# Third attention of a fused block: scores from padded key rows in 64-row matmuls, weighing in 32-row matmuls, keys packed by GpSimd and turned behind the output product

## The edit

The scores use one 64-row matmul per head and batch instead of one 128-row matmul per pair of heads and batch. ScalarE writes the keys with a gap at both ends of each batch row (`kp3`), so VectorE only fills in the condition's key. GpSimd packs `kp3` into `kpl` for the key turns, and no longer spreads the probabilities. The weighing reads `PTc` itself with 32-row matmuls in two rounds, with a wait between them. TensorE's order becomes weighing, scores, output product, key turns; ScalarE's order follows it, and the exponential of tiles 0 to 7 stays behind the key copies.

```diff
-            def diag3(t):
-                pool.wait_ge(c_ptc, t + 1)
-                pool.tensor_tensor(PTd, PTc.rearrange("p (h o q) -> p h o q", h=H3, o=1).broadcast_to([P, H3, 2, L]),
-                                   cs("jm2").rearrange("p (o i u) -> p o i u", o=1, u=1).broadcast_to([P, H3, 2, L]), ALU.mult).then_inc(c_ptd, 1)
+            def pack3(t):
+                pool.wait_ge(c_ks, 2 * t + 2)
+                if t >= 1:
+                    pool.wait_ge(c_t, t)
+                pool.tensor_copy(kpl.rearrange("p c (j n) -> p c j n", j=J), kp3[:, :, :, 1:L + 1]).then_inc(c_pk, 1)
...
             def tile3(t, pieces=()):      # GpSimd
-                if t >= 1:
-                    diag3(t - 1)
                 if t < T:
+                    pack3(t)
                     shift3(t)
...
             def weigh3(t):
-                pe.wait_ge(c_ptd, t + 1)
+                pe.wait_ge(c_ptc, t + 1)
...
-                for f in range(2):
+                for i in range(2):
+                    if i:
+                        pe.wait_ge(c_pj, 2 * t + 1)
                     for h in range(H3):
-                        o = 64 * (h % 2)
-                        ins = mm(PS[o:o + 64, 4 + f, (h // 2) * 64:(h // 2 + 1) * 64], kt3[64 * f:64 * f + 64, 64 * h:64 * h + 64],
-                                 PTd[64 * f:64 * f + 64, h].rearrange("p i q -> p (i q)"), start=True, stop=True)
-                ins.then_inc(c_pv, 1)
+                        for f in range(2):
+                            j = 2 * i + f
+                            r = slice(32 * j, 32 * j + 32)
+                            o, at = 64 * (h % 2), i * 256 + (h // 2) * L
+                            ins = mm(PS[o:o + 64, 4 + f, at:at + L], kt3[r, 64 * h:64 * h + 64], PTc[r, h * L:(h + 1) * L], start=True, stop=True)
+                    ins.then_inc(c_pj, 1)

             def keys3(t):                 # TensorE
-                pe.wait_ge(c_ks, 2 * t + 2)
+                pe.wait_ge(c_pk, t + 1)
...
             def scores3(t):
                 pe.wait_ge(c_kx, t + 1)
+                pe.wait_ge(c_ks, 2 * t + 2)
...
                     for j in range(J):
-                        ins = mm(PS[32 * j:32 * j + 32, 2 + c // 4, (c % 4) * 68:(c % 4 + 1) * 68], qs[:, c, 32 * j:32 * j + 32],
-                                 kx3[:, c, j].rearrange("p h k -> p (h k)"), start=True, stop=True)
+                        for i in range(2):
+                            r = slice(64 * i, 64 * i + 64)
+                            ins = mm(PS[32 * j:32 * j + 32, 2 + i, c * K3:(c + 1) * K3], qs[r, c, 32 * j:32 * j + 32], kp3[r, c, j, :], start=True, stop=True)
...
             def tile3(t, pieces=()):      # TensorE
                     weigh3(t - 1)
                 if t < T:
+                    scores3(t)
+                if t >= 1:
+                    output3(t - 1)
+                if t < T:
                     keys3(t)
-                    scores3(t)
-                if t >= 1:
-                    output3(t - 1)
...
             def tile3(t, pieces=()):      # ScalarE
                 if t < T:
                     if t >= 1:
-                        act.wait_ge(c_kx, t)
-                    project3s(t, kpl, "bk3", c_k, c_ks)
+                        act.wait_ge(c_s, t)
+                        act.wait_ge(c_pk, t)
+                    project3s(t, kp3[:, :, :, 1:L + 1], "bk3", c_k, c_ks)
                 if t >= 1:
                     weighed3(t - 1)
+                if t >= 1:
+                    out3(t - 1)
                 if t < T:
                     keys3s(t)
                 if t < TH:
                     softexp3(t)
-                if t >= 1:
-                    out3(t - 1)
...
             def keys3(t):                 # VectorE
-                dve.wait_ge(c_ks, 2 * t + 2)
...
-                for f in range(2):
-                    o = slice(64 * f, 64 * f + 64)
-                    dve.tensor_copy(kx3[o, :, :, f, 0], ak3[o, :].rearrange("p (c b) -> p c b", c=C3)[:, :, J * t:J * t + J])
-                    ins = dve.tensor_copy(kx3[o, :, :, f, 1:L + 1], kpl[o].rearrange("p c (j n) -> p c j n", j=J))
-                ins.then_inc(c_kx, 1)
+                dve.tensor_copy(kp3[:, :, :, 0], ak3[:, :].rearrange("p (c b) -> p c b", c=C3)[:, :, J * t:J * t + J]).then_inc(c_kx, 1)
```

More of the change, by code:

```diff
@@ L176, in program @@
         qs = ar(0, 1024).rearrange("p (c n) -> p c n", c=C3)
-        kpl = ar(1024, 1024).rearrange("p (c n) -> p c n", c=C3)
-        kx3 = ar(2048, 2176).rearrange("p (c j h k) -> p c j h k", c=C3, j=J, h=2)
+        kp3 = ar(1024, C3 * J * K3).rearrange("p (c j k) -> p c j k", c=C3, j=J)
+        kpl = ar(2112, 1024).rearrange("p (c n) -> p c n", c=C3)
         kt3 = ar(4224, 1024)
@@ L183, in program @@
         PTc = ar(6848, 512)
-        PTd = ar(7360, 1024).rearrange("p (h i q) -> p h i q", h=H3, i=2)
         aT3 = ar(8384, 1024).rearrange("p (c n) -> p c n", c=C3)
@@ L236, in program @@
              "mixp mix osq ors on utm").split())
-        (c_q, c_qs, c_k, c_ks, c_kx, c_t, c_ts, c_s, c_s1, c_mx, c_s3, c_p, c_pn, c_ptc, c_pie, c_ptd, c_pit, c_pits, c_pv, c_at,
+        (c_q, c_qs, c_k, c_ks, c_pk, c_kx, c_t, c_ts, c_s, c_s1, c_mx, c_s3, c_p, c_pn, c_ptc, c_pie, c_pit, c_pits, c_pj, c_at,
          c_y, c_ys, c_yt, c_ytm, c_lg, c_zero) = (sem(f"c_{n}") for n in (
-             "q qs k ks kx t ts s s1 mx s3 p pn ptc pie ptd pit pits pv at y ys yt ytm lg zero").split())
+             "q qs k ks pk kx t ts s s1 mx s3 p pn ptc pie pit pits pj at y ys yt ytm lg zero").split())
         (d_ex, d_exps, d_oh, d_cum, d_slot, d_sc, d_xt, d_xts, d_f1, d_f1s, d_f2, d_ye, d_yt, d_yts, d_x1t, d_x1s, d_out, d_fin,
@@ L468, in zero3 @@
                 pool.wait_ge(a_s, T)
-                pool.memset(kx3, 0.0).then_inc(c_zero, 1)
+                pool.memset(kp3, 0.0).then_inc(c_zero, 1)
                 pool.memset(EZ[:, :, 0:D], 0.0).then_inc(d_zt, 1)
@@ L476, in shift3 @@
                 pool.tensor_tensor(Sc, Sc, mx3.rearrange("p (h o) -> p h o", o=1).broadcast_to([P, H3, K3]), ALU.subtract).then_inc(c_s3, 1)
-            def diag3(t):
-                pool.wait_ge(c_ptc, t + 1)
+            def pack3(t):
+                pool.wait_ge(c_ks, 2 * t + 2)
                 if t >= 1:
-                    pool.wait_ge(c_pv, t)
-                pool.tensor_tensor(PTd, PTc.rearrange("p (h o q) -> p h o q", h=H3, o=1).broadcast_to([P, H3, 2, L]),
-                                   cs("jm2").rearrange("p (o i u) -> p o i u", o=1, u=1).broadcast_to([P, H3, 2, L]), ALU.mult).then_inc(c_ptd, 1)
+                    pool.wait_ge(c_t, t)
+                pool.tensor_copy(kpl.rearrange("p c (j n) -> p c j n", j=J), kp3[:, :, :, 1:L + 1]).then_inc(c_pk, 1)
             def tile3(t, pieces=()):
-                if t >= 1:
-                    diag3(t - 1)
                 if t < T:
+                    pack3(t)
                     shift3(t)
@@ L850, in tile3 @@
                 if t < T:
-                    keys3(t)
                     scores3(t)
@@ L854, in tile3 @@
                     output3(t - 1)
+                if t < T:
+                    keys3(t)
                 for piece in pieces:
@@ L1114, in project3s @@
                         act.wait_ge(ready, 2 * t + 1 + c // 4)
-                    ins = A(dst[:, c, :], PS[:, c // 4, (c % 4) * P:(c % 4 + 1) * P], ACT.Identity, bias=wt(bias, c, c + 1))
+                    ins = A(dst[:, c], PS[:, c // 4, (c % 4) * P:(c % 4 + 1) * P].rearrange("p (j n) -> p j n", j=J), ACT.Identity, bias=wt(bias, c, c + 1))
                     if c % 4 == 3:
@@ L1134, in weighed3 @@
             def weighed3(t):
-                act.wait_ge(c_pv, t + 1)
+                act.wait_ge(c_pj, 2 * t + 2)
+                a4 = aT3.rearrange("p c (i f q) -> p f i c q", i=2, f=2)
                 for f in range(2):
-                    A(aT3[:, :, 64 * f:64 * f + 64], bank(4 + f).rearrange("p (c n) -> p c n", c=C3), ACT.Copy).then_inc(c_at, 1)
+                    A(a4[:, f], bank(4 + f).rearrange("p (i c q) -> p i c q", i=2, c=C3), ACT.Copy).then_inc(c_at, 1)
             def out3(t):
@@ L1150, in tile3 @@
                         act.wait_ge(c_zero, 1)
-                    project3s(t, qs, "bq3", c_q, c_qs)
+                    project3s(t, qs.rearrange("p c (j n) -> p c j n", j=J), "bq3", c_q, c_qs)
                 if t >= 1:
@@ L1473, in mask3 @@
                 for i in range(2):
-                    dve.scalar_tensor_tensor(out=Sc[:, 8 * i:8 * i + 8, :], in0=PS[:, 2 + i, 0:272].rearrange("p (h k) -> p h k", h=8), scalar=1.0 / 8.0,
+                    dve.scalar_tensor_tensor(out=Sc[:, i:H3:2, :], in0=PS[:, 2 + i, 0:272].rearrange("p (h k) -> p h k", h=8), scalar=1.0 / 8.0,
                                              in1=cs("band").rearrange("p (o k) -> p o k", o=1).broadcast_to([P, 8, K3]), op0=ALU.mult, op1=ALU.add).then_inc(c_s1, 1)
@@ L1491, in norm3 @@
                 if t >= 1:
```

(2 more changed lines are left out.)

## The computation

```python
k = (x @ WK_w + WK_b).reshape(Bx, Lx, nh, d)
...
pad_k = jnp.pad(k, ((0, 0), (1, 1), (0, 0), (0, 0)))
k_shift = jnp.stack([pad_k[:, t:Lx + t] for t in range(3)], axis=3)
...
K = jnp.concatenate([akb, k_shift], axis=3)
V = jnp.concatenate([avb, k_shift], axis=3)
scores = jnp.einsum('blhd,blhjd->blhj', q, K) / jnp.sqrt(jnp.float32(d))
alphas = jax.nn.softmax(scores, axis=-1)
att = jnp.einsum('blhj,blhjd->blhd', alphas, V).reshape(Bx, Lx, nh * d)
return att @ WO_w + WO_b
...
x = x + _L0_attn_ref(_L0_cond_ref(x, ...), ...)
x = x + _L0_ffn_ref(_L0_cond2_ref(x, ...), ...)
```

## Baseline

| | before |
|---|---|
| median time of 3 runs | 822.53 us |
| profiled execution, its time | 817.14 us |
| its span | 815.3 us |
| TensorE matmul busy | 467.5 us (57%) |
| VectorE busy | 546.5 us (67%) |
| ScalarE busy | 314.5 us (39%) |
| GpSimd busy | 336.3 us (41%) |
| granted TensorE clock, mean | 0.72 |
| chain that ended last, by engine | VectorE 38%, TensorE 23%, issue 15%, GpSimd 12%, ScalarE 8% |

### Profiler output for the unedited kernel

The page is one execution under the profiler, slowest core; times in us unless marked ns, Lnnn a source line. Parts: engine busy times, 40 slices in busy tenths (PEclk is TensorE's granted clock), DMA queues, the critical chain, the costliest instruction groups (busy, mean ns, idle before and its releaser), DMA issues.

```text
span 815.3 us, 13460 instructions
## 1 busy us (share of the span) xinstructions
PE 467.5 (57%) x5316; PEld 390.4 (48%) x5316; DVE 546.5 (67%) x1114; ACT 314.5 (39%) x725; POOL 336.3 (41%) x336
## 2 busy tenths in 40 slices
PE   4774764543922326748666935351878777423980
PEld 2664543543711313647655835341667667411760
DVE  4778888998999676474868583747464664550554
ACT  6434547512401325765253521342554454101430
POOL 4353516558883230324564463402112323253361
PEclk8897875555655559676586886575999999555995
DMA  7020000032002051000500002000500000011116
GB/s 243 2 52 1 2 0 1 1 72 33 1 1 52 1 114 52 1 1 28 79 1 2 2 0 53 0 2 0 207 2 2 8 9 11 17 36 53 50 44 163
DMA packets 57910, 28.51 MB, mean 35 GB/s; under 512 B 37264, under 2 KB 53456, under 8 KB 57656
## 3 DMA queue, kind: packets, MB, share of 16 engines
q1 hardware_dynamic: 56056, 24.28, 12.0%
q0 software_dynamic: 1792, 3.38, 1.2%
HBM read 16.18 MB, written 11.46 MB: 34 GB/s over the span
## 4 chain that ended last, share of the span: by engine, by line
DVE 38%; PE 23%; issue 15%; POOL 12%; ACT 8%; DMA 3%; SPq 0%; POOLq 0%; DVEq 0%; ACTq 0%
DVE AR L1362 4%; DVE AR L1360 4%; DVE AR L1340 3%; PE PS L830 3%; POOL xscr L497 2%; PE PS L926 2%; POOL AR L483 2%; PE PS L786 2%; ACT AR L1115 2%; PE PS L933 2%; DVE AR L1308 1%; PE PS L822 1%; DVE AR L1431 1%; PE PS L763 1%; DVE AR L1246 1%
## 5 line engine op out<-in xcount | busy, mean ns | idle before, releaser
L476 POOL TENSOR_TENSOR AR<-AR,SM 128x544 f32<-128x544 f32 x16 | 17.6, 1100 | 193.3 <-DVE SM L1477 193.3
L786 PE MATMUL PS<-XT,W 128*128 128x128 f32 x512 | 82.0, 325 | 23.2 <-ACT AR L1115 23.1
L786 PEld LDWEIGHTS PS<-XT,W 128*128 128x128 f32 x512 | 76.0, 233 | 28.0 <-ACT AR L1115 26.0
L1115 ACT ACTIVATE AR<-PS,W 128x128 f32<-128x128 f32 x256 | 69.0, 370 | 12.9 <-PE PS L786 12.9
L1340 DVE SCALAR_TENSOR_TENSOR AR<-AR,W 128x992 f32<-128x992 f32 (+29 forms) x60 | 67.3, 1121 | 1.7
L806 PE MATMUL PS<-AR 64*64 64x64 f32 x1024 | 37.6, 250 | 35.8 <-POOL AR L483 22.3
L806 PEld LDWEIGHTS PS<-AR 64*64 64x64 f32 x1024 | 35.3, 161 | 40.3 <-POOL AR L483 28.5
L1362 DVE TENSOR_TENSOR AR<-AR 128x744 f32<-128x744 f32 (+30 forms) x62 | 44.4, 716 | 2.1
L483 POOL TENSOR_TENSOR AR<-AR,Cn 128x1024 f32<-128x1024 f32 x16 | 31.2, 1951 | 30.8 <-DVE AR L1493 30.6
L1360 DVE TENSOR_TENSOR AR<-AR 128x744 f32<-128x744 f32 (+30 forms) x62 | 41.5, 669 | 1.8
L497 POOL DMA_INDIRECT xscr<-AR,SM x32 | 31.1, 972 | 25.6 <-DVE SM L1619 17.0
(11 more groups left out here) (255 smaller groups left out, 1333.1 us busy)
## 6 DMA issues: line engine op xcount, KB each, us to landing
AR<-fc SPq DMA_DIRECT2D x2, 2048.0 KB, 11.2
W<-w SPq DMA_DIRECT2D x1, 2531.0 KB, 11.9
yscr<-AR SPq DMA_DIRECT2D x8, 256.0 KB, 4.7
AR<-yscr SPq DMA_DIRECT2D x8, 256.0 KB, 5.0
xscr<-AR SPq DMA_DIRECT2D x1, 1225.5 KB, 8.0
AR<-xscr SPq DMA_DIRECT2D x16, 64.5 KB
XT<-xT SPq DMA_DIRECT2D x4, 256.0 KB, 7.2
vscr<-AR SPq DMA_DIRECT2D x2, 512.0 KB, 2.6
```

Source lines behind the costliest of these rows:

```text
L786: ins = mm(PS[:, c // 4, (c % 4) * P:(c % 4 + 1) * P], wt(name, c * P, (c + 1) * P), x, start=True, stop=True)
L1115: ins = A(dst[:, c, :], PS[:, c // 4, (c % 4) * P:(c % 4 + 1) * P], ACT.Identity, bias=wt(bias, c, c + 1))
```

## Measured

Change in run time: +2.4%.

The changed kernel takes 840.73 us (median of 4 runs, 839.99 to 843.29) against 822.57 us beside it (4 runs, 818.62 to 823.39): a ratio of 1.0236, 95% interval 1.0197 to 1.0275. That is slower, by 18 us between the medians. The profiled executions stand further apart, with spans of 841.4 against 815.3 us: the profiled one of before took 817.14 us, less than any of these four runs, and the profiled one after, 843.29 us, is the slowest of its four. So some 8 of the 26 us that the profiles show come from the choice of the executions.

The account below looks back on a forecast made before the run. It took VectorE to set the pace in tiles 0 to 7 and TensorE in tiles 8 to 15. Terms of +9, -1.3 and -2.5 gave about +5 us: 827.5 us, range 812 to 840.

Parts of the forecast that it names:

- the sum per tile: Tiles 8 to 15, TensorE nearly the whole loop: costs less hidden copies and waits net about +1.1 us a tile, +9.
- The waits for GpSimd's spreading and VectorE's copies mostly go: Tiles 8 to 15: TensorE's waits of 0.65 and 0.40 us mostly go, -0.9 us a tile.
- A record costs 18 ns whatever its size: Tiles 8 to 15: 128 score records instead of 64 take 2.3 us, +1.15; weighing, also 128, +0.5.
- ScalarE's copies of the turned keys: Tiles 8 to 15: copies of 1.09 us precede next projections, +1.1 a tile; output's copy hides behind key turns, about -0.7.
- Tiles 0 to 7 gain 12 to 13 us: VectorE sets the pace: fewer waits and copies gain 12 to 13 us, later exponential returns 10, net -2.5.
- The last tile gives back 1.3 us: Last tile: without GpSimd's step of some 1.9 us, it gives back about 1.3 us.
- The other side: Half-size matmul records cost half, late exponential hides under VectorE's filler work: about 812 us; faster by over 0.5% had 0.33.

## Review

### Why the prediction was wrong

The prediction was 827.5 us with a range of 812 to 840. The direction was right, the size was not: 840.73 us, a ratio of 1.0236.

The main cause of the measured outcome is the new order of the work on TensorE. It puts the 128 small weighing records and the 128 small score records side by side, with the output product right behind them. TensorE runs out of instructions inside the pair, and the granted clock is at half when the output product runs. With the old order put back and every small matmul kept, the kernel took 813.34 us against 822.92 before (ratio 0.9871). With 8 wide turns added between the two bursts and nothing else changed, it took 824.39 against 818.88 (1.0063). In tiles 8 to 15, whose pace TensorE sets, moving only the key turns (with ScalarE's copies of them and the exponential of tiles 0 to 7) ahead of the output product gave next to nothing (141.8 us against 142.6). Over the whole kernel, that move with the bursts left side by side gave 825.9 us against 818.88 (1.0048). By these ratios, which stand beside different chips, about half of the 3.7% between the two orders (1.0236 / 0.9871) goes with the late key copies and the late exponential, ahead of tiles 8 to 15; the loss against the kernel before lies in tiles 8 to 15 and in the one just ahead of them.

- **The step that failed: the sum per tile took TensorE's matmuls at the clock and without the gaps of before.** It had +1.1 us a tile and +9 us over tiles 8 to 15. Measured from the turn that closes tile 7 on TensorE to the one that closes tile 15: +20.9 us. TensorE's busy time grew by 18.9 us there, 8.3 of them in output products of unchanged shape, since the granted clock was 0.76 instead of 0.90. It also stood for 12.7 us in gaps over 0.5 us that end 2.2 to 2.8 us after an instruction packet. Neither term was in the sum.
- **The waits for GpSimd's spreading and VectorE's copies mostly go, -0.9 us a tile.** They did go, and they were larger than in the one tile that the sum was read from: 18.2 us over the eight tiles, 2.3 a tile. The gaps took most of it back, so that TensorE's idle time went from 29.6 to 31.0 us.
- **A record costs 18 ns whatever its size.** Right for the weighing: 128 records on 32 rows took 2.34 us, 18 ns each. Too dear for the scores: unbroken, 128 records took 1.34 us at full clock, 10.5 ns each, and 1.57 us at half, so +0.2 to +0.4 us where +1.15 was expected. And wrong as a rule: on 64 rows and 64 columns of weights a record took 29 ns with 32 columns streamed, 30 ns with 64.
- **ScalarE's copies of the turned keys, now just ahead of the next projections, cost 1.1 us a tile; the output's copy hides behind the key turns for 0.7.** Those two nearly cancel in tiles 8 to 15: without that move 141.8 us, with it 142.6. Ahead of them they do not: the move cost 13.2 us by the turn of tile 7, in one execution of each kernel.
- **Tiles 0 to 7 gain 12 to 13 us on VectorE's waits and copies and lose 10 to the exponential, which now comes after the output product and the key copies, net -2.5.** Up to the turn of tile 6, 4.0 us earlier, the direction holds, and the two causes are there: VectorE's wait for ScalarE's keys (29.8 us) is gone, and its wait for the exponential grew by 16.8 us, 28.2 against 11.4. Its wait for scores did not shrink as foreseen, it grew from 17.8 to 28.7 us. The next tile takes 10.5 us more, and two gaps behind packets, 7.1 us, stand in it, which were not foreseen; so tiles 0 to 7 end 6.4 us later and not 2.5 earlier. With the old order back, two such gaps (5.4 us) are still there.
- **The last tile gives back 1.3 us.** The last tile's turn comes 15.2 us after the one before it, against 15.5; most of that credit did not appear. With the old order back it comes 14.4 us after.
- **The other side: small records cost less and the late exponential hides, 812 us.** The first half was partly true, 10.5 ns a record of the scores at full clock. The second half was not.

With one of the two small-matmul parts alone, the kernel took 817.03 us (weighing on 32 rows, ratio 0.9937) and 827.75 us (scores on 64 rows, 1.0059), both in the old order. That the two together in the old order reach 0.9871 is more than their product, 0.9996; that kernel also has ScalarE writing the padded keys and VectorE free of the key copies, which I take for the rest but did not run alone.

What stays open is how clock and supply act on each other, for every run that put other work between the two bursts changed both. As time in the trace, the new order cost TensorE 10.4 us of busy time and 7.8 us of idle time in those tiles, against the old order with the same matmuls. In one tile the clock fell 0.4 us before the gap opened, and in six it fell inside a gap or at its end, so the gap is not its only cause. A gap doesn't always bring it down either: with the 32-row weighing alone, 1.26 us of standing at 646.6 us left it at full. Whether it falls for the small share of the array that such matmuls use was not isolated, and neither was whether the 8 wide turns help by being wide or only by the time between the bursts. Cutting the weighing on 64 rows, which doubles the records on twice the rows, kept the clock for six of the last eight output products but also made the weighing longer.

### What to carry to other kernels

Before cutting matmuls into smaller ones, count what stands next to them: one burst of 128 records in about 2 us was supplied with few gaps (none to 5.8 us over eight tiles), two such bursts side by side were not (12.7 us), and a short stretch of wide work between them (here 8 turns in 1.09 to 1.97 us) paid for itself more than twice over: 10.6 us added over seven tiles, and 15.7 us less in the end. Mind also what stands right behind the bursts: with the old order the clock fell too, but mostly not for the output product. Judge a reordering apart from the change that it travels with: here everything but the order was worth -1.3% and the order +3.7% (1.0236 / 0.9871). When TensorE shows idle time with no releaser inside a run of small matmuls, look at the times of the instruction packets, and when a matmul of unchanged shape takes 3.75 us instead of 2.05, read the granted clock of its stretch and what ran just before.

### What the runs showed of the hardware

Inside bursts of small matmuls and right behind them TensorE stood still until 2.2 to 2.9 us after an instruction packet, for up to 3.7 us at a time.

The price of a small record at full clock followed its rows and weight columns and hardly its streamed columns: 10.5 ns (64 rows, 32 weight columns, 34 streamed), 18 ns (32, 64, 32), 18 ns (32, 64, 64), 29 ns (64, 64, 32), 30 ns (64, 64, 64). The order in which the parts of the array alternate differs between them too and was not held fixed. Half the clock made the first hardly dearer (12.3 ns), but the last nearly twice as dear: 64 such records took 1.91 us at full clock and 3.32 us at half.

VectorE's scan of 64 columns takes 1.97 us in the kernel before, where it starts at 633.88 us beside GpSimd's spreading (633.82 to 635.71), and 0.29 us in the kernel after, which has no spreading. The spreading and the scan before, and the scan after:

```profile
633.82 1.89 POOL L483 TENSOR_TENSOR AR<-AR,Cn 128x1024 f32<-128x1024 f32 x1 [4.19 <-DVE AR L1493]
633.88 1.97 DVE L1599 TENSOR_TENSOR_SCAN SM<-Cn,SM 128x64 f32<-128x64 f32 x1
```
```profile
648.65 0.29 DVE L1600 TENSOR_TENSOR_SCAN SM<-Cn,SM 128x64 f32<-128x64 f32 x1
```

The Trainium skill, "SBUF — State Buffer", section "SBUF: two separate sides", says that a VectorE instruction with two SBUF inputs and a GpSimd instruction that reads SBUF lock a shared pair of ports against each other: the one that starts first has it for its whole length, and the other blocks. The trace agrees: the scan ends at 635.85, 0.14 us after the spreading.
